# Last layer norm of a transformer layer: the last two pairs of row blocks summed on TensorE

## The diff under test

For the last block (layer norm 11) the running sums now take pairs 0 to 5 alone. `fold_end(11)` is issued behind the addition of chunk 13. The sums of pairs 6 and 7, and of their squares, go straight to TensorE: `last_stats` accumulates, in each of the two PSUM banks, the folded sum and four chunks. The squares of these two pairs lie in the two `sqt` buffers. In blocks 0 and 1 each fold is issued one pair later, so that pairs 6 and 7 are both folded behind the 16th addition.

```diff
-FOLD = {pair: i for i, pair in enumerate(pair for pair in SQUARES if pair[1])}
+FOLD = {pair: i for i, pair in enumerate(pair for pair in SQUARES if pair[1] and pair < (11, 6))}
...
+    def last_sqt(p):
+        return (FOLD[(11, 5)] + p + 1) % 2
...
+        def last_stats():
+            c0, _ = ln_cols(11)
+            e.wait_ge(s_ab, 11)
+            e.wait_ge(s_sf, 17)
+            e.matmul(ps[P_SUM][:, c0:343], ones[:, :], S[S_SET[11]][:, 0, c0:343], start=True, stop=False)
+            e.wait_ge(s_sf, 18)
+            e.matmul(ps[P_SQ][:, c0:343], ones[:, :], S2[S_SET[11]][:, 0, c0:343], start=True, stop=False)
+            for p in (6, 7):
+                e.wait_ge(s_x5, 32 + 2 * p + 2)
+                for k in (2 * p, 2 * p + 1):
+                    mm = e.matmul(ps[P_SUM][:, c0:343], ones[:, :], x4c(2, k)[:, c0:343],
+                                  start=False, stop=(k == 15))
+                if p == 7:
+                    mm.then_inc(s_st, 1)
+                e.wait_ge(s_sq, SQI[(11, p)] + 1)
+                for c in range(2):
+                    mm = e.matmul(ps[P_SQ][:, c0:343], ones[:, :], sqt[:, last_sqt(p), c, c0:343],
+                                  start=False, stop=(p == 7 and c == 1))
+                if p == 7:
+                    mm.then_inc(s_st, 1)
...
-        ln_stats(11)
+        last_stats()
...
-            if p == 0:
+            if (n, p) >= (11, 6):
+                e.wait_ge(s_fQ, FOLD[(11, p - 2)] + 1)
+                dst = sqt[:, last_sqt(p), :, :]
+            elif p == 0:
...
         def fold_end(n):
...
-            f = FOLD[(n, 7)] + 1
+            f = FOLD[(n, 5 if n == 11 else 7)] + 1
...
         for b in range(3):
             for s in range(SL):
                 add_f8(s, b)
-                if s % 2 and s >= 3:
+                if b < 2 and s % 2 and s >= 5:
+                    fold4(9, "f8", b, s // 2 - 2)
+                if b == 2 and s % 2 and 3 <= s < 15:
                     fold4(9, "f8", b, s // 2 - 1)
+                if (b, s) == (2, 13):
+                    fold_end(11)
...
-            fold4(9, "f8", b, 7)
-            fold_end(9 + b)
+            if b < 2:
+                fold4(9, "f8", b, 6)
+                fold4(9, "f8", b, 7)
+                fold_end(9 + b)
```

## The program it belongs to

```python
x = layernorm(x + time_and_channel_mix(x))      # 7 weight matrices, 2048 x 2048
w_t = clip(round(weight / scale), -1, 1)        # scale = mean(abs(weight))
x = layernorm(x + einsum('bsi,oi->bso', x, w_t * scale) + bias)
```

## Where the time went without the edit

| what | us |
|---|---|
| median of 3 runs | 1094.24 |
| lowest and highest run | 1087.9, 1094.92 |
| the profiled execution | 1086.15 |
| span of its slowest core, in the trace | 1084.6 |
| TensorE busy in that span | 1003.5 |
| VectorE busy | 622.8 |
| ScalarE busy | 425.2 |

### Profiler output for the unedited kernel

The page is one execution under the profiler, slowest core; times in us unless marked ns, Lnnn a source line. Parts: engine busy times, 40 slices in busy tenths (PEclk is TensorE's granted clock), DMA queues, the critical chain, the costliest instruction groups (busy, mean ns, idle before and its releaser), DMA issues.

```text
span 1084.6 us, 19391 instructions; the slowest of 8 cores (1062.2 to 1084.6 us)
## 1 busy us (share of the span) xinstructions
PE 1003.5 (93%) x6342; PEld 654.7 (60%) x6342; DVE 622.8 (57%) x967; ACT 425.2 (39%) x783; POOL 84.1 (8%) x170
## 2 busy tenths in 40 slices
PE   6979999999999999889989899999999999899960
PEld 3646566666666666546656565666666666566630
DVE  5977893111113333534978878144555557877988
ACT  4877782334331111012245668511111122665340
POOL 2100001000001011100012000000000000000000
PEclk8988888889999999989989899999999999999985
DMA  9831509979997989992599615799989742200114
GB/s 221 166 105 20 97 3 136 233 169 193 218 218 138 199 163 208 209 235 114 135 216 197 141 35 105 168 200 198 198 176 208 153 106 68 83 1 2 72 59 182
DMA packets 51794, 155.89 MB, mean 144 GB/s; under 512 B 5744, under 2 KB 17136, under 8 KB 51696
## 3 DMA queue, kind: packets, MB, share of 16 engines
q0 software_dynamic: 18144, 66.07, 36.7%
q1 hardware_dynamic: 29520, 68.86, 22.1%
q10 hardware_dynamic: 4032, 19.73, 5.5%
HBM read 195.40 MB, written 21.10 MB: 200 GB/s over the span
## 4 chain that ended last, share of the span: by engine, by line
PE 72%; DVE 8%; issue 7%; DMA 6%; ACT 5%; SPq 1%; DVEq 1%; ACTq 1%; POOL 0%; POOLq 0%
PE ps L578 70%; DMA wsl<-wt_o 3%; DMA zb<-xB 3%; ACT aT L646 2%; DVE X L878 1%; DVE x4b L878 1%; PE ps L522 1%; PE ps L517 1%; SPq L340 1%; DVE x4a L878 1%; DVE S L949 1%; DVE S L952 1%; ACT aT L717 0%; ACT L632 0%; ACTq L781 0%
## 5 line engine op out<-in xcount | busy, mean ns | idle before, releaser
L578 PE MATMUL ps<-M,wsl 128*128 128x342 bf16 (+1 forms) x2304 | 360.9, 323 | 9.7 <-POOL M L476 8.9
L578 PEld LDWEIGHTS ps<-M,wsl 128*128 128x128 bf16 x2304 | 234.4, 102 | 136.0 <-issue 11.5
L578 PE MATMUL ps<-mb,wsl 128*128 128x342 bf16 (+2 forms) x1536 | 236.5, 318 | 17.2 <-ACT Xh L682 7.0
L578 PE MATMUL ps<-Xh,wsl 128*128 128x342 bf16 (+1 forms) x1536 | 222.9, 308 | 0.0
L578 PEld LDWEIGHTS ps<-mb,wsl 128*128 128x128 bf16 x1536 | 152.7, 100 | 101.4 <-issue 21.1
L578 PEld LDWEIGHTS ps<-Xh,wsl 128*128 128x128 bf16 x1536 | 149.4, 97 | 73.4 <-issue 0.2
L908 DVE TENSOR_TENSOR tmp<-ps,s_t 128x342 f32<-128x342 f32 (+1 forms) x48 | 24.5, 511 | 198.0 <-PE ps L578 198.0
L578 PE MATMUL ps<-Xh,w 128*128 128x342 bf16 (+1 forms) x768 | 112.9, 310 | 0.0
L578 PEld LDWEIGHTS ps<-Xh,w 128*128 128x128 fp8e4 x768 | 75.6, 98 | 37.8 <-issue 1.2
L672 ACT ACTIVATE r_t<-ps 128x342 f32<-128x342 f32 (+1 forms) x48 | 21.9, 457 | 147.5 <-PE ps L578 147.5
L1025 DVE TENSOR_TENSOR tmp<-ps,r_t 128x342 f32<-128x342 f32 (+1 forms) x48 | 24.5, 510 | 93.8 <-PE ps L578 93.8
(11 more groups left out here) (110 smaller groups left out, 854.3 us busy)
## 6 DMA issues: line engine op xcount, KB each, us to landing
ffst<-wt_ffn SPq DMA_DIRECT2D x56, 512.0 KB, 7.4
wsl<-wt_r POOLq DMA_DIRECT2D x18, 512.0 KB, 7.4
wsl<-wt_k POOLq DMA_DIRECT2D x18, 512.0 KB, 9.3
wsl<-wt_v POOLq DMA_DIRECT2D x18, 512.0 KB, 9.7
x1s<-X ACTq DMA_DIRECT2D x12, 688.0 KB, 14.1
xp<-x1s SPq DMA_DIRECT2D x48, 172.0 KB, 7.0
wsl<-wt_o POOLq DMA_DIRECT2D x16, 512.0 KB, 22.7
wsl<-wt_ck POOLq DMA_DIRECT2D x16, 512.0 KB, 14.9
```

What stands on the lines that cost most here:

```text
L578: mm = e.matmul(bank(key)[:, lo:W], lhs[:, k, :], rhs, start=(k == 0), stop=(k == CH - 1))
```

## Timing with the edit

Run time went down by 2.9%.

In the comparison made right after the prediction the changed kernel took 1074.31 us (median of 4 executions, 1063.12 to 1085.99), the kernel before 1094.58 us (median of 4, 1087.9 to 1097.41). The ratio was 0.9706, with a 95% interval of 0.9643 to 0.9769: 2.9% faster. The prediction was 1091 us, with a range of 1085 to 1097.

What follows compares the result with a forecast made beforehand. VectorE was taken to bound the kernel's end; four additions moved to idle TensorE save about 3.1 us, the later folds count nothing, giving 1091 us, likeliest between 1085 and 1097 us.

Steps and rivals of the forecast that it cites:

- the starting level: Whole kernel: 1094.2 us taken as the time before the change; the times before spread over 7 us.
- The additions taken off VectorE: End of the last block: four additions, 1.56 us per pair, leave VectorE; variance at 1063.44 instead of 1066.56 us.
- TensorE's ten products: End: ten 32-bit products instead of two take 5.8 to 12.7 us, over by 1062.6 us, 0.8 us before VectorE asks.
- Nothing behind that changes: Behind the last variance: the rest stays as it was, so the gain is about 3.1 us, 0.3%.
- The later folds of the first two blocks: Blocks 0 and 1: work on VectorE moves without being removed and TensorE does not wait there; counted as nothing.
- The way to a slower kernel: First two blocks: square buffers freed late, ScalarE evicts late, TensorE waits 4.8 us in each; about 1101 us.

## Afterwards

### Why the prediction missed the time and had the mechanism

**The main cause of the measured 2.9% is not the change.** The kernel before had four cores at a granted TensorE clock of 0.81 from 80 to 240 us in its profile, in the first projections, where both kernels run the same instructions: the slowest of them did 850 matmuls there, and a core with a clock of 0.99 does 986, so these four came out of that stage some 20 us late (its last matmul ended at 439 to 441 us instead of 418 to 421). A granted clock of 0.81 lies between TensorE's two levels, 1.2 GHz (0.50) and 2.4 GHz (1.00), and is no mix of the two: it is 0.81 in either half of that stretch. Run again, the unchanged kernel before took 1065.65 to 1068.62 us in seven of 31 executions (those with no core at the lower clock), and the changed kernel 1063.12 to 1064.24 in three of ten; in the others some cores were at the lower clock, whichever kernel it was. Like with like the change is worth 2.7 us on the mean span of a core (1062.7 to 1060.0) and 0.4% on the time (1068.40 to 1064.07). That two of the first four executions of the changed kernel, and none of the first four of the kernel before, had no core at the lower clock was luck: at 7 in 31 such executions, a set of four has none of them in about a third of all cases (an estimate, 24/31 to the fourth power). Nothing here shows that the change alters how often it happens; the stretch begins at about 78 us, and the first instruction that the change moves runs more than 800 us later. Why some cores are granted less in some executions stays open, and so does why the first four of the kernel before took 2 to 11 us more than the 1086.15 of its profile; the 24 later executions with such cores took 1082 to 1213 us.

**The step that failed was the starting level.** The forecast of 1091 us, with 0.93 on a change within 1%, took the median of 1094.24 us as the level of the kernel and subtracted 3.1; its range, 1085 to 1097, came from the spread of the three times before, 1087.9 to 1094.92, which all lay at the level with the lower clock. The per-core view of the kernel before had the two dies at 1065.7 and 1083.5 us, at a granted clock of 0.962 and 0.938. A time with half of the cores 18 us behind the others, lost in a stage that the change leaves alone, is no level to subtract 3 us from; a second case near 1064 us, without cores at the lower clock, and a range that reached down to it, could be read from that view.

**The additions taken off VectorE: right to some hundredths.** The forecast was 1066.56 - 3.12 = 1063.44 us for the variance, since pairs 6 and 7 cost 1.56 us each in a stretch where VectorE never rests. Measured from the last matmul, the variance came after 16.77 instead of 19.90 us: 3.13 us earlier, on every core. With the end alone changed it was the same 16.77 us.

**TensorE's ten products: in time, and cheaper than feared.** The forecast bounded them by 5.8 to 12.7 us, from 0.58 us for one in the stream and 1.27 us for one after a pause of 13 us. In the slowest core they ran from 1028.95 to 1035.94 us, 7.0 us with a wait for the last addition in between. They now begin 3.0 us after the last projection and not 13; the granted clock stayed at 1.00, a product took 0.57 to 0.65 us, and VectorE asked 6.8 us after the last one. The shorter pause alone does not settle it: on three of the eight cores, after the same 3.0 us, the granted clock was 0.50 at first and the first two products started 1.27 us apart. There too the variance did not wait; on the core where they took longest it came 4.8 us after the last product.

**"Nothing behind that changes": wrong by 0.86 us.** From the variance to the end the kernel before took 18.11 us, the changed one 18.97. VectorE's work in it is the same; the last store lands 4.2 us after its issue (4.1 to 5.0 over the cores) instead of 3.3 (3.25 to 3.53). A load of instructions, one packet of queue 14, had moved into that store: the folds taken away were twelve instructions of VectorE, so its program reached the next load later. With twelve idle waits put into VectorE's program 900 us earlier the load was back at 12 to 13 us before the end, and the end took 34.89 us instead of 35.75, which is 38.00 - 3.11: the whole forecast gain. That this one load costs the 0.86 us is thus shown, against the rival that the closer spacing of the stores or TensorE's ten products do. How it does so stands in the DMA packets: of the sixteen parts of the last store fifteen end together, and the sixteenth 0.64 to 1.67 us later on all 24 cores that were profiled with the load in the store, at most 0.19 us later on the 32 with the load elsewhere. The Trainium skill (Runtime: NRT & Kernel Launch, section Instruction fetch mechanics) says that the sequencer fetches its instructions over a DMA queue of its own, block by block, and that crossing a block boundary costs "one DMA tail-bump, mostly hidden". This trace agrees that loads of instructions have queues of their own (8 and 14), and on hidden for the place 12 us before the end, where no other packet moves; inside the last store it was not hidden and cost 0.86 us.

**The later folds of the first two blocks: worth nothing, as counted.** Alone they left every stage as it was (from the last matmul 19.90 us to the variance and 37.94 to the end, 121.15 for the last projection). The way to a slower kernel, evictions held up by squares that wait for their buffers, did not happen: TensorE ran through the last projection in the same 121 us.

### What to carry to other kernels

Before a small gain is subtracted from a median, look at the spans and the granted clock of every core: if half of the cores are 18 us behind in a stage that the change leaves alone, the time of the next comparison is decided there. Where one engine works without a gap to the end, what is taken off it is gained in full (3.13 us where 3.12 were counted), as long as the engine that gets the work is done before it is asked (here 4.8 us before, or more). And fewer instructions move the places where the program is loaded: look at what the last store shares its time with (here 0.86 us of the 3.13).

### What the runs showed of the hardware

- A load of instructions of one packet inside the last store delayed the end by 0.86 us: it held up one of the store's sixteen parts, which ended 0.64 to 1.67 us after the fifteenth. Some 10 us earlier, in a gap between two stores, it cost nothing that shows.
- The lower clock came per pair of neighbouring cores (0 and 1, 2 and 3, and so on): in no execution on record did one core of a pair have it without the other. Of the changed kernel's first executions one had cores 4 and 5 at 0.945 and 0.943, with the cores beside them at 0.963 and more. In the profiles a stretch at 0.81 lasted 158 to 162 us. In seven of the 31 later executions of the kernel before no core had it.
- The same 32-bit product of 342 columns took 0.57 to 0.65 us from start to start where the granted clock was 1.00, and 1.27 us where it was 0.50. After a pause of TensorE of 13.3 us it was 0.50 on all eight cores of the kernel before; after one of 3.0 us it was 1.00 on five cores of the changed kernel and 0.50 on three.
